# Seven block products in place of eight in a graph layer, and its centring moved to ScalarE

## What was changed

In the 8 odd pairs of passes 1 to 3 a chunk is summed in seven block products (a Strassen-Winograd form) in place of eight. Of adj's four blocks VectorE makes four sums S1 to S4, split in high and low like the blocks; three plain blocks (not A21) and four sums are two groups of slots. GpSimd makes four combinations T1 to T4 of the four blocks of V in pass 0, kept as high and low parts. The products go to eight banks: BA, BE, BF and BG, which are common to several outputs, and the four output banks C11 to C22. At the end of a pass the common banks are added to one another (ScalarE copies one, VectorE adds three), to the output banks and to the residual. All of passes 1 to 3 use the same eight banks; pass 0 keeps eight products in banks 0 to 3. To make room in SBUF several double buffers of pass 0 and of the residual are single now, and raw and X have three slots instead of four. The centring of x moves from VectorE to ScalarE, with a negated mean as its bias. The order of pairs in passes 1 to 3 is 16, 1, 0, 3, 2, ..., 15, 14, with 16 for L0_gnn_x. The host lays out adj's blocks in another order.

```diff
@@ -11,16 +11,55 @@
...
-RAW = 4
-HL = 3
-XRING = 4
+RAW = 3
+RING = 3
+XRING = 3
...
+A22, A11, A12, A21 = range(4)
+G11, G21, G12, G22 = range(4)
+S1, S3, S2, S4 = range(4)
+T1, T3, T2, T4 = range(4)
+BA, BE, BF, BG, C11, C12, C21, C22 = range(8)
+FAST = tuple(range(1, PAIRS, 2))
+ORDER0 = (PAIRS, *range(PAIRS))
+ORDER = (PAIRS, *(i for j in range(0, PAIRS, 2) for i in (j + 1, j)))
+def pass_of(c):
+    return c // STEPS
+def pair_of(c):
+    return (ORDER if c >= STEPS else ORDER0)[c % STEPS]
+def fast(c):
+    return c >= STEPS and pair_of(c) in FAST
+def first_group(c):
+    return c + sum(fast(d) for d in range(c))
...
+            def combine(s):
+                n = t_before(s)
+                b11, b12, b21, b22 = vf[:, 0, 0:P], vf[:, 0, P:F], vf[:, 1, 0:P], vf[:, 1, P:F]
+                pool.wait_ge(vf_ready, s + 1)
+                if n:
+                    pool.wait_ge(tL_ready, n)
+                nc.gpsimd.tensor_tensor(Tf[:, T1], b12, b11, ALU.subtract).then_inc(tpart, 1)
+                nc.gpsimd.tensor_tensor(Tf[:, T3], b22, b12, ALU.add).then_inc(tpart, 1)
+                pool.wait_ge(tpart, 3 * n + 1)
+                nc.gpsimd.tensor_tensor(Tf[:, T2], b22, Tf[:, T1], ALU.add).then_inc(tpart, 1)
+                pool.wait_ge(tpart, 3 * n + 3)
+                nc.gpsimd.tensor_tensor(Tf[:, T4], b21, Tf[:, T2], ALU.subtract).then_inc(tf_ready, 1)
...
             def a_high(c):
-                act.wait_ge(raw_loaded[c % RAW], raw_count(c))
-                if c >= HL:
-                    act.wait_ge(summed, 4 * (c - HL + 1))
-                nc.scalar.activation(aH[:, c % HL], raw[:, c % RAW], ACT.Copy).then_inc(aH_ready, 2)
+                g = first_group(c)
+                blocks = 3 if fast(c) else 4
+                raw_in(act, c)
+                slot_free(g)
+                nc.scalar.activation(aH[:, slot(g), 0:blocks], raw[:, c % RAW, 0:blocks], ACT.Copy)\
+                    .then_inc(aH_ready, 2)
+                if fast(c):
+                    act.wait_ge(s_ready, sum(fast(d) for d in range(c)) + 1)
+                    slot_free(g + 1)
+                    nc.scalar.activation(aH[:, slot(g + 1)], S[:], ACT.Copy).then_inc(aH_ready, 2)
...
+            def centre(s):
+                b = s % 2
+                act.wait_ge(mean_ready, s + 1)
+                if s:
+                    act.wait_ge(hT_ready, s)
+                for k in range(2):
+                    last = nc.scalar.activation(xc[:, k], X[:, s % XRING, k], ACT.Identity, bias=negmean[:, b, k:k + 1])
+                last.then_inc(xc_ready, 1)
+            def first_sum(p):
+                act.wait_ge(summed, 4 * first_group(p * STEPS + STEPS - 1))
+                if p >= 2:
+                    act.wait_ge(complete, 4 * p)
+                nc.scalar.activation(E[:, 0], acc[:, BA], ACT.Copy).then_inc(e0_ready, 1)
...
+            def sums(c):
+                n = sum(fast(d) for d in range(c))
+                r = raw[:, c % RAW]
+                raw_in(dve, c)
+                if n:
+                    before = max(d for d in range(c) if fast(d))
+                    dve.wait_ge(aL_ready, 2 * first_group(before) + 4)
+                nc.vector.tensor_tensor(S[:, S1:S3 + 1], r[:, A21:A21 + 1].to_broadcast([P, 2, G]), r[:, A22:A11 + 1],
+                                        ALU.subtract).then_inc(spart, 1)
+                dve.wait_ge(spart, 2 * n + 1)
+                nc.vector.tensor_tensor(S[:, S2], r[:, A11], S[:, S1], ALU.subtract).then_inc(spart, 1)
+                dve.wait_ge(spart, 2 * n + 2)
+                nc.vector.tensor_tensor(S[:, S4], r[:, A12], S[:, S2], ALU.subtract).then_inc(s_ready, 1)
             def a_low(c):
-                dve.wait_ge(aH_ready, 2 * c + 2)
-                nc.vector.tensor_tensor(aL[:, c % HL], raw[:, c % RAW], aH[:, c % HL].bitcast(f32), ALU.subtract)\
+                g = first_group(c)
+                blocks = 3 if fast(c) else 4
+                dve.wait_ge(aH_ready, 2 * g + 2)
+                nc.vector.tensor_tensor(aL[:, slot(g), 0:blocks], raw[:, c % RAW, 0:blocks],
+                                        aH[:, slot(g), 0:blocks].bitcast(f32), ALU.subtract).then_inc(aL_ready, 2)
+            def s_low(c):
+                g = first_group(c) + 1
+                dve.wait_ge(aH_ready, 2 * g + 2)
+                nc.vector.tensor_tensor(aL[:, slot(g)], S[:], aH[:, slot(g)].bitcast(f32), ALU.subtract)\
                     .then_inc(aL_ready, 2)
...
+            def aggregate(s):
                 b = s % 2
                 dve.wait_ge(bn_ready, s + 1)
                 if s >= 2:
                     dve.wait_ge(rstd_ready, s - 1)
+                    dve.wait_ge(xc_ready, s - 1)
                 for k in range(2):
                     last = nc.vector.bn_aggr(mv[:, b, k, :], bn[:, b, k, :])
                 last.then_inc(mv_ready, 1)
-                if s >= 2:
-                    dve.wait_ge(hT_ready, s - 1)
                 dve.wait_ge(mv_ready, s + 1)
-                for k in range(2):
-                    last = nc.vector.tensor_scalar(xc[:, b, k], X[:, s % XRING, k], mv[:, b, k, 0:1], None,
-                                                   ALU.subtract)
-                last.then_inc(xc_ready, 1)
...
+            def bank_done(p, j):
+                dve.wait_ge(summed, 4 * first_group(p * STEPS + STEPS - 1) + j + 1)
+            def evacuate_first():
+                dve.wait_ge(res_loaded, 16)
+                dve.wait_ge(bias_loaded, 16)
                 for j in range(4):
-                    dve.wait_ge(summed, 4 * (p * STEPS + STEPS - 1) + j + 1)
-                    nc.vector.scalar_tensor_tensor(out=res[:, p % 2, j], in0=acc[:, (p % 2) * 4 + j],
-                                                   scalar=bias_s[:, j % 2:j % 2 + 1], in1=res[:, p % 2, j],
-                                                   op0=ALU.add, op1=ALU.add).then_inc(evacuated, 1)
+                    bank_done(0, j)
+                    nc.vector.scalar_tensor_tensor(out=res[:, j], in0=acc[:, j], scalar=bias_s[:, j % 2:j % 2 + 1],
+                                                   in1=res[:, j], op0=ALU.add, op1=ALU.add).then_inc(complete, 1)
+            def fast_sums(p):
+                n = 4 * (p - 1)
+                dve.wait_ge(e0_ready, p)
+                nc.vector.tensor_tensor(E[:, 1], acc[:, BF], E[:, 0], ALU.add).then_inc(epart, 1)
+                dve.wait_ge(epart, n + 1)
+                nc.vector.tensor_tensor(E[:, 2], acc[:, BG], E[:, 1], ALU.add).then_inc(epart, 1)
+                dve.wait_ge(epart, n + 2)
+                nc.vector.tensor_tensor(E[:, 3], acc[:, BE], E[:, 2], ALU.add).then_inc(epart, 1)
+                nc.vector.tensor_tensor(E[:, 1], acc[:, BE], E[:, 1], ALU.add).then_inc(epart, 1)
+            def add_plain(p, out_, in_, count):
+                for j in range(4):
+                    bank_done(p, j)
+                    nc.vector.scalar_tensor_tensor(out=out_[:, j], in0=acc[:, C11 + j],
+                                                   scalar=bias_s[:, j % 2:j % 2 + 1], in1=in_[:, j],
+                                                   op0=ALU.add, op1=ALU.add).then_inc(count, 1)
+            def add_residual(p, count, n):
+                dve.wait_ge(res_loaded, 16 * (p + 1))
+                nc.vector.tensor_tensor(res[:], E[:], res[:], ALU.add).then_inc(count, n)
...
+            for c in range(STEPS + 1, CHUNKS):
+                if c + 1 < CHUNKS and fast(c + 1) and c % STEPS:
+                    sums(c + 1)
                 a_low(c)
-                if c % STEPS == 1:
-                    evacuate(pass_of(c) - 1)
-            evacuate(PASSES - 1)
+                if fast(c):
+                    s_low(c)
+                if c % STEPS == 0:
+                    p = pass_of(c) - 1
+                    fast_sums(p)
+                    dve.wait_ge(epart, 4 * p)
+                    add_plain(p, E, E, evacuated)
+                    sums(c + 1)
+                    dve.wait_ge(evacuated, 4 * p)
+                    add_residual(p, complete, 4)
+            fast_sums(PASSES - 1)
+            dve.wait_ge(epart, 4 * (PASSES - 1))
+            add_residual(PASSES - 1, epart, 1)
+            dve.wait_ge(epart, 4 * (PASSES - 1) + 1)
+            add_plain(PASSES - 1, res, res, complete)
...
             def sum_half(c, kh):
-                pe.wait_ge(aL_ready, 2 * c + kh + 1)
-                for g in range(2):
+                g = first_group(c)
+                pe.wait_ge(aL_ready, 2 * g + (kh + 1 if c == 0 else 2))
+                for rows in range(2):
                     for nh in range(2):
-                        last = product(c, (pass_of(c) % 2) * 4 + g * 2 + nh, kh, nh, 2 * kh + g,
-                                       c % STEPS == 0 and kh == 0, False)
+                        first = c % STEPS == 0 and kh == 0
+                        if first and pass_of(c) >= 2:
```

(194 more changed lines are left out.)

94 lines of the change are left out of this document (44 added, 50 removed).

## The computation

```python
h = jnp.maximum(_layernorm(x, axis=-1), 0.0)          # x: 4096 x 256, float32
support = jnp.concatenate((adj @ h, adj, L0_gnn_x), axis=1)   # adj: 4096 x 4096
return x + support @ weight + bias                    # weight: (256 + 4096 + 256) x 256
```

## The kernel as it stood

| | |
|---|---|
| time, median of 3 | 420.31 us (418.3 to 420.31) |
| time of the profiled execution | 420.35 us |
| its span in the trace | 418.6 us |
| TensorE busy | 408.6 us, 98%, 1916 matmuls |
| VectorE (DVE) busy | 225.5 us, 54% |
| ScalarE (ACT) busy | 152.4 us, 36% |
| GpSimd (POOL) busy | 25.2 us, 6% |
| chain that ended last | PE 95%, DVE 2%, DMA 2%, issue 1% |
| DMA | 88.92 MB, mean 212 GB/s |

### Its profile

One profiled execution on the slowest core, in us unless ns is written; L12 is line 12 of the kernel. 1 busy time (PEld: TensorE's weight loads), 2 busy tenths in 40 slices (PEclk: granted clock), 3 DMA queues, 4 the chain that ended last, 5 costly groups with the idle time before them and its releaser, 6 DMA issues.

```text
span 418.6 us, 4749 instructions
## 1 busy us (share of the span) xinstructions
PE 408.6 (98%) x1916; PEld 341.3 (82%) x1916; DVE 225.5 (54%) x264; ACT 152.4 (36%) x121; POOL 25.2 (6%) x110
## 2 busy tenths in 40 slices
PE   5899999999999999999999999999999999999996
PEld 5788888888888888888888888888888888888885
DVE  3898878788666633344445544433336444444422
ACT  4445253442525333333333333333333333333310
POOL 2231121211100100000000100000000000000000
PEclk9899999999999999999999999999999999999999
DMA  8989468564426975545555956555555855555002
GB/s 267 409 307 382 168 244 310 192 259 142 187 100 252 355 297 183 192 179 186 186 193 195 376 219 203 200 202 200 189 183 184 283 189 192 194 196 200 0 2 100
DMA packets 16471, 88.92 MB, mean 212 GB/s; under 512 B 1857, under 2 KB 1857, under 8 KB 6977
## 3 DMA queue, kind: packets, MB, share of 16 engines
q1 hardware_dynamic: 15120, 80.75, 53.2%
q0 software_dynamic: 1040, 7.34, 4.4%
q10 hardware_dynamic: 288, 0.52, 0.4%
HBM read 84.41 MB, written 4.19 MB: 212 GB/s over the span
## 4 chain that ended last, share of the span: by engine, by line
PE 95%; DVE 2%; DMA 2%; issue 1%; ACT 0%; ACTq 0%; DVEq 0%
PE acc L383 29%; PE acc L385 29%; PE acc L384 29%; PE acc L426 2%; PE acc L427 2%; PE acc L428 2%; DMA w3raw<-w 2%; PE acc L412 1%; DVE hL L300 0%; DVE bn L275 0%; DVE vf L312 0%; DVE res L327 0%; DVE V L337 0%; ACT V L236 0%; DVE xc L290 0%
## 5 line engine op out<-in xcount | busy, mean ns | idle before, releaser
L263 DVE TENSOR_TENSOR aL<-raw,aH 128x2048 fp32r<-128x2048 f32 x67 | 153.5, 2292 | 153.5 <-ACT aH L206 153.5
L383 PE MATMUL acc<-aH,V 128*128 128x512 f32 x544 | 214.1, 394 | 0.0
L384 PE MATMUL acc<-aH,V 128*128 128x512 f32 x544 | 212.5, 391 | 0.0
L385 PE MATMUL acc<-aL,V 128*128 128x512 f32 x544 | 212.5, 391 | 0.0
L206 ACT ACTIVATE aH<-raw 128x2048 fp32r<-128x2048 f32 x67 | 128.2, 1914 | 174.7 <-PE acc L385 174.7
L385 PEld LDWEIGHTS acc<-aL,V 128*128 128x128 f32 x544 | 102.4, 188 | 22.1
L384 PEld LDWEIGHTS acc<-aH,V 128*128 128x128 f32 x544 | 102.6, 189 | 20.4
L383 PEld LDWEIGHTS acc<-aH,V 128*128 128x128 f32 x544 | 102.6, 189 | 20.4
L220 ACT ACTIVATE hH<-acc 128x512 fp32r<-128x512 f32 x16 | 9.5, 595 | 57.9 <-PE acc L412 57.9
L426 PE MATMUL acc<-w1H,hH 128*128 128x256 f32 x64 | 18.4, 287 | 4.7 <-DVE hL L300 4.6
L300 DVE SCALAR_TENSOR_TENSOR hL<-acc,hH 128x512 fp32r<-128x512 f32 x16 | 11.0, 690 | 18.2 <-ACT hH L220 18.2
(11 more groups left out here) (31 smaller groups left out, 81.0 us busy)
## 6 DMA issues: line engine op xcount, KB each, us to landing
raw<-adj SPq DMA_DIRECT2D x64, 1024.0 KB, 4.8
X<-xn SPq DMA_DIRECT2D x16, 256.0 KB, 6.4
w2s<-w SPq DMA_DIRECT2D x16, 256.0 KB, 3.2
res<-xt POOLq DMA_DIRECT2D x4, 1024.0 KB, 6.2
raw<-xg SPq DMA_DIRECT2D x3, 1024.0 KB, 4.9
out<-res POOLq DMA_DIRECT2D x3, 1024.0 KB, 5.1
raw<-xg SPq DMA_DIRECT2D x2, 512.0 KB, 7.1
out<-res SPq DMA_DIRECT2D x4, 256.0 KB, 2.5
```

Source lines behind the costliest of these rows:

```text
L263: nc.vector.tensor_tensor(aL[:, c % HL], raw[:, c % RAW], aH[:, c % HL].bitcast(f32), ALU.subtract)\
L383: nc.tensor.matmul(acc[:, bank], V[:, kh, i, 0, n], high, start=first, stop=False)
L384: nc.tensor.matmul(acc[:, bank], V[:, kh, i, 1, n], high, start=False, stop=False)
L385: return nc.tensor.matmul(acc[:, bank], V[:, kh, i, 0, n], low, start=False, stop=last)
```

## Expected

TensorE was taken to set the time in the last three passes, with DVE's work costing at pass boundaries. 420.3 - 16.6 + 12.6 + 2.4 + 2.9 + 0.5 = 422.1, taken as 421.5 us, range 412 to 428.

## On the chip

Slower: a run takes 2.6% more time than it did.

The changed kernel takes 429.91 us (median of 4, 429.39 to 431.03), the kernel before beside it 419.43; the ratio is 1.0255, 95% interval 1.0215 to 1.0295. It is 2.5% slower.

A forecast was written before the change was run, and what follows sets the result against it.

The forecast's parts named there:

- The saving: In each of 24 chunks of the last three passes one block product of three matmuls (0.69 us) drops: -16.6 us.
- The later boundaries: At two pass boundaries DVE's in-order work makes TensorE wait: 3.8 us, then another 2.5; twice 6.3, +12.6 us.
- The first boundary and the end: First boundary, evicting the old way, loses 2.4 us; bank sums and residual before the four final evictions cost 2.9.
- The cost of pass 0: In pass 0, single buffers, extra T parts and the centring on ScalarE: +0.5 us.
- The steady loop: Fast plus plain chunk: DVE 8.9 us against TensorE 10.4; the loop stays TensorE's, half a microsecond to spare.
- the sum of 422.1: Whole kernel: 420.3 - 16.6 + 12.6 + 2.4 + 2.9 + 0.5 = 422.1 us.
- My rounding down from 422.1 to 421.5: Whole kernel: forecast taken as 421.5 us, since some waits may overlap.

## Review

### Why the prediction was wrong

The forecast was 421.5 us, range 412 to 428, with 38% for slower. The kernel took 429.91 against 419.43: slower by 10.5, outside the range.

**The main cause of the slowdown** is that the seven-product form pays for 16.3 us of matmuls with work on VectorE, GpSimd and ScalarE, placed where TensorE waits for it: at the boundaries of passes and the end 16.5 us, in pass 0 6.3 us, in the steady loop 2.5. With the bank sums and the residual cut to a column the kernel took 424.7 us, with T not made in pass 0 424.8, with both 420.2. With nothing left out, and only VectorE's order behind the ends of passes changed, it took 424.0, and with that order (the residual not spread) and the bank sums and the residual cut 418.4.

**The saving: right.** Three matmuls at 0.69 us in each of 24 chunks were to bring 16.6 us. A chunk shrank from 5.44 to 4.76 us, 16.3 in all.

**The later boundaries: the mechanism right, the loss 11.0 where 12.6 were forecast.** I had counted DVE's operations in program order: low part, bank sums, evictions, sums, residual, low part, ready 14.9 us after the last chunk's start; the trace has 242.73 - 228.84 = 13.9. The loss ahead of the first chunk of seven products was 2.9 where 3.8 were forecast, nearly all of it a gap of 2.6 us. Behind it the forecast had 2.5 us more at the next chunk of eight products, and 2.4 were lost there. In pass 3 that was a gap of 1.9; in pass 2 the gap was 0.5, as TensorE ran the stretch ahead of it at a granted clock of 0.76, and both passes lost the same 2.4. VectorE set the time, so the clock cost nothing there. The loss isn't the work alone but its order too: the same work in another order cut the three boundaries together from 13.9 to 8.3 us.

**The first boundary and the end: right.** 2.4 and 2.9 us forecast, 3.0 and 2.6 measured.

**The cost of pass 0: the step that failed.** I put it at +0.5 us and it was 6.3. The prediction gave no working for that term. The parts of T stand in a ring that crosses three engines, by what they read and by program order: V on VectorE, the inverse root of the next pair and four operations on GpSimd, the copy of T on ScalarE and, behind it in order, the copy of adj, its low part on VectorE, and only then, next in VectorE's order, the next V. For an odd pair that took 9.4 us where TensorE's step is 7.43, and two steps together about 15.0 against 14.85, with no reserve. With T not made in pass 0 its loss fell from 6.3 to 0.6 us, and 424.8 us were measured; that run still had X in three slots, the single buffers and the centring on ScalarE. Of the 6.3 us 2.5 were lost by the third chunk, 1.3 in the last two and 2.5 between. Whether another order (the copy of adj ahead of that of T) would do away with the ring was not tried.

Two things stand beside T. The first is the loads of X, whose queue waits for V: behind the first load VectorE waited 8.1 us for X in the changed kernel, up to 3.4 at a time, and not at all before. What they cost is not settled: in three further runs with the same pass 0 these waits came to 1.9 to 3.3 us, and pass 0 still lost 6.3 to 6.6, of which 4.1 to 4.4 by the third chunk, with a granted clock of 0.79 from 33 to 41 us where the changed kernel had 1.00. The second is the centring. Put back on VectorE, with T made, pass 0 lost 3.8 us in the trace taken, so 2.6 of the 6.3 seem to come from T and the centring on ScalarE together; but the time, 431.06 us (427.69 to 433.65), shows no difference, and there is only this one trace.

One of these GpSimd operations took 0.79 us at 41.93 and 0.46 at 56.96; beside the slow one VectorE subtracted two SBUF operands (0.78 us where it else takes 0.68), beside the quick one it was idle until 57.23. All six of the 32 that took 0.79 us or more ran beside that subtraction. The Trainium skill, page "SBUF — State Buffer", section "SBUF: two separate sides", says that GpSimd and a VectorE operation with two SBUF inputs exclude each other on a shared port pair; the stretched pair agrees. What these 0.3 us each cost the kernel was not tried.

**The steady loop: forecast free, measured 2.5 us.** The forecast had half a microsecond to spare, and that was right for most chunks, where TensorE lost 0.00 to 0.05 us, but it left out the loads. VectorE waited 16 times for adj, 11.8 us in all, ahead of the sums; the sums read a chunk earlier than its low part did. Once per pass or so TensorE saw it, in 0.2 to 0.7 us:

```profile
177.03 5.77 DMA raw<-adj
182.82 1.24 DVE S L365
...
185.42 2.30 DVE aL L376
187.76 0.50 PE acc L545
```

This is the chain of the changed kernel: a load of 5.8 us (4.8 was the median before), the sums, the low part, TensorE. That a fourth slot of raw would take it away is argued and was not tried, nor was the low part ahead of the sums; nor is it settled how the 2.5 us divide between late loads and the restarts of TensorE, whose first matmul after a wait takes 0.50 us.

**The balance.** Against the sum of 422.1, 5.8 us came from pass 0, 2.5 from the steady loop, 0.6 from the first boundary and 0.3 from the smaller saving; 1.6 less went to the later boundaries and 0.3 less to the end. That makes 429.4, the time of the execution whose trace this is. So pass 0 alone carries most of the miss. My rounding down from 422.1 to 421.5 for waits that might overlap had nothing in the rows behind it.

### What to carry to other kernels

Where a change trades the bottleneck engine's work for work on engines with room, add up the room once more at every place where the pipeline starts, ends or switches: there the new work has no neighbour to hide behind, and what comes in order before the first operand counts whole. In a stage where one item passes through several engines, follow it round through all of them, by their waits and by their program order, until the first engine starts the next item, and compare that ring with the bottleneck's step; busy shares of each engine alone say nothing of it. An in-order engine's program order is cheap to change: moving one low part ahead of sums that TensorE didn't need yet, and spreading the residual over later chunks, together gave back 6 us.

### What the runs showed of the hardware

The granted clock after a gap of TensorE of 1.95 to 1.97 us was not the same each time. At the first boundary of the changed kernel it stayed at 1.00; at the same place, with T not made and the bank sums and the residual cut to a column, it was this (stretch and length in us; busy us and count of PE, PEld, DVE, ACT and POOL; granted clock, DMA share, GB/s):

```profile
149.90:157.40 7.50, 7.31 (x25) 5.86 (x26) 6.20 (x6) 0.27 (x1) 0.00 (x0) 0.77 0.70 261
157.40:162.00 4.60, 4.60 (x22) 3.71 (x21) 2.82 (x3) 3.41 (x2) 0.00 (x0) 1.00 0.07 30
```

and the chunk took 7.2 us instead of 5.44. The two later boundaries of the changed kernel itself:

```profile
242.80:250.00 7.20, 6.68 (x22) 5.00 (x22) 7.03 (x6) 1.91 (x2) 0.54 (x1) 0.76 1.01 375
...
336.50:344.00 7.50, 5.53 (x22) 4.05 (x23) 7.33 (x6) 3.40 (x2) 0.54 (x1) 1.00 1.02 383
```

Both stretches follow a gap of 2.6 us and hold the same work. At the lower of its two levels (1.2 instead of 2.4 GHz) TensorE started matmuls 0.42 us apart (243.95, 244.37), at the full one 0.23. The Trainium skill, page "TensorE: Matmul & The Clock Gate", section "What's actually happening", says that the array's clock is gated down to half when it has been less busy lately; the 0.42 against 0.23 agrees. So a gap of 2 us can cost 1.7 us more than itself, or nothing, and it costs nothing extra where another engine sets the pace anyhow.
